# Later routing as single steps in free quarters of eight iterations, in a recurrent mixer with a top-2 mixture of experts

### What is the reference?

```python
xn = _layernorm(x, axis=-1)
# s: the mixer, with its own norm of xn
u = norm(xn) @ in_w + in_b
g, v = jnp.split(u, 2, axis=-1)
v = _causal_dwconv(v, dw_w, dw_b) + _ssm(v, log_decay, mix_w, mix_b)
s = xn + sigmoid(g) * v @ out_w + out_b
# f: the experts
logits = flat_x @ Wr
top_vals, top_idx = jax.lax.top_k(logits, 2)
rw = jax.nn.softmax(top_vals, axis=-1)
h = jax.nn.silu(einsum('nc,ech->neh', flat_x, Wg)) * einsum('nc,ech->neh', flat_x, Wu)
eo = einsum('neh,ehc->nec', h, Wd) * DEPTH_SCALE
f = einsum('ne,nec->nc', combine, eo)      # combine: rw at the two chosen experts
x = x + s * silu(f)
```

### What does the change do?

The two late routings and the three late tables become numbered steps (13 for a choice, 13 for the places, 21 for a table), and each quarter of VectorE that holds no mixer piece takes one or two of them. Each step waits for the one before it at its start and no longer at its end. The places of the fourth stage move from iteration 5 to 6, its table from 6 to 7, and iterations 0 to 7 are unrolled instead of 0 to 6; the scatters of the third and fourth stages begin at quads 6 and 14 instead of 5 and 12. In the head, TensorE makes the logits of the second stage's last sequence ahead of the turn of the next, ScalarE makes the first sequence's z between two weight conversions and calls Silu once before the loop, and the copy of the late logits moves into iteration 0.

```diff
-    LATE_R = 2
-    LATE_COUNT = (16, 40)
-    LATE_T0 = S * ROUTE_B[LATE_R]
-    LATE_ITERS = 7
+    LATE_S = 2
+    LATE_CHOICE, LATE_PLACE, LATE_TABLE = (1, 5), (2, 6), (0, 3, 7)
+    LATE_COUNT = [8 * it for it in LATE_PLACE]
+    LATE_ITERS = 8
+    LATE_T0 = S * B0[LATE_S]
+
+    FREE = (1, 2, 5, 12, 13, 14, 17, 21, 25, 29)
+    CHOICE_STEPS, PLACE_STEPS, TABLE_STEPS = 13, 13, 21
...
-        ROW_QUADS = ((0, (TILE0[1] - 5) // QT), (5, (TILE0[2] - 5) // QT),
-                     (12, (TILE0[3] - 21) // QT))
+        ROW_QUADS = ((0, (TILE0[1] - 5) // QT), (2 * LATE_PLACE[0] + 2, (TILE0[2] - 5) // QT),
+                     (2 * LATE_PLACE[1] + 2, (TILE0[3] - 21) // QT))
...
             expert_hi(6)
+            for j in range(S):
+                make_z(0, j)
             turned(13, 14)
...
             keep_turned(15)
-            act.wait_ge(s_lg, B)
-            act.activation(late_logits, logits[LATE_R][:, LATE_T0 * E:NS * E], ACT.Copy
-                           ).then_inc(s_lgl, 1)
...
+            act.activation(silu_h[:, 0, 0:1], ones_f, ACT.Silu)
+
+            def keep_late_logits():
+                act.wait_ge(s_lg, B)
+                act.activation(late_logits, logits[LATE_S][:, LATE_T0 * E:NS * E], ACT.Copy
+                               ).then_inc(s_lgl, 1)
...
-                    if ends and it in (2, 5) and 4 * k + slot == 1:
-                        weigh((2, 5).index(it) + LATE_R)
+                    if ends and it == 0 and 4 * k + slot == 1:
+                        keep_late_logits()
+                    if ends and it in LATE_PLACE and 4 * k + slot == 5:
+                        weigh(LATE_PLACE.index(it) + LATE_S)
...
+            route = Linked(dve, s_r)
+
+            def step_done(instruction):
+                route(instruction, wait=False)
...
+            def choose(s, n):
...
+                if n == 0 and s >= LATE_S:
                     dve.wait_ge(s_lgl, 1)
...
+                elif n == 0:
+                    dve.wait_ge(s_lg, B0[s + 1])
+                route.wait()
+                if n < 5:
+                    pick(n, lg, max1_m[:, 0:tiles], code[:, :, 0:1], same, first_e)
+                elif n == 5:
+                    step_done(V.scalar_tensor_tensor(out=rest, in0=first_e, scalar=-3e38, in1=lg,
+                                                     op0=ALU.mult, op1=ALU.add))
+                elif n < 11:
+                    pick(n - 6, rest, max2_m[:, 0:tiles], code[:, :, 1:2], same, second_e)
...
+            def table(s, n):
...
+                elif n == 12:
+                    step_done(V.tensor_tensor(out=begun, in0=seg_first[:, low:high]
+                                              .rearrange("p (a m) -> p a m", a=1)
+                                              .to_broadcast([P, tiles, m]),
+                                              in1=tile_no[:, a:end]
+                                              .rearrange("p (i a) -> p i a", a=1)
+                                              .to_broadcast([P, tiles, m]), op=ALU.is_le))
+                elif n == 13:
+                    step_done(V.tensor_tensor(out=begun, in0=begun, in1=seg_step[:, 0:m]
+                                              .rearrange("p (a m) -> p a m", a=1)
+                                              .to_broadcast([P, tiles, m]), op=ALU.mult))
+                elif n == 14:
+                    step_done(V.tensor_reduce(out=place_no[:, 0:tiles], in_=begun, axis=AX.X,
+                                              op=ALU.add))
...
             def late_pieces(it, n):
 
-                if it in (0, 3, 6):
-                    s = (0, 3, 6).index(it) + 1
-                    if n == 1:
-                        number_tiles(s)
-                    elif n == 5:
-                        find_tiles(s)
-                    elif n == 9:
-                        sum_steps(s)
-                    elif n == 13:
-                        keep_tiles(s)
-                elif it in (1, 4):
-                    r = (1, 4).index(it) + LATE_R
-                    if n == 5:
-                        choose_first(r)
-                    elif n == 13:
-                        choose_second(r)
-                elif it in (2, 5):
-                    r = (2, 5).index(it) + LATE_R
-                    if n == 1:
-                        copy_late_counts(r)
-                    elif n == 5:
-                        place_first(r)
-                    elif n == 13:
-                        place_last(r)
+                if it in LATE_PLACE and n == 3:
+                    copy_late_counts(LATE_PLACE.index(it) + LATE_S)
+                if n not in FREE:
+                    return
+                at_, of = FREE.index(n), len(FREE)
+                if it in LATE_CHOICE:
+                    for m in range(CHOICE_STEPS * at_ // of, CHOICE_STEPS * (at_ + 1) // of):
+                        choose(LATE_CHOICE.index(it) + LATE_S, m)
+                elif it in LATE_PLACE and at_ >= 2:
+                    at_, of = at_ - 2, of - 2
+                    for m in range(PLACE_STEPS * at_ // of, PLACE_STEPS * (at_ + 1) // of):
+                        place(LATE_PLACE.index(it) + LATE_S, m)
+                elif it in LATE_TABLE:
+                    for m in range(TABLE_STEPS * at_ // of, TABLE_STEPS * (at_ + 1) // of):
+                        table(LATE_TABLE.index(it) + LATE_S - 1, m)
...
-            logits_of(ROUTE_B[1] + 1, ROUTE_B[2] + 1)
+            logits_of(B0[1] + 1, B0[2] - 1)
+            route_logits(B0[2] - 1)
+            turn(B0[2])
+            logits_of(B0[2], B0[2] + 1)
             count(1)
-            logits_of(ROUTE_B[2] + 1, B)
+            logits_of(B0[2] + 1, B)
...
+                elif c == 0:
+                    pe.wait_ge(s_lgl, 1)
                 project(b, c, 1, s_v)
...
             pe.wait_ge(s_te, 1)
-            pe.wait_ge(s_lgl, 1)
```

### Where does the old version spend its time?

One profiled execution on the slowest core, in us unless ns is written; L12 is line 12 of the kernel. 1 busy time (PEld: TensorE's weight loads), 2 busy tenths in 40 slices (PEclk: granted clock), 3 DMA queues, 4 the chain that ended last, 5 costly groups with the idle time before them and its releaser, 6 DMA issues.

```text
span 665.4 us, 14421 instructions
## 1 busy us (share of the span) xinstructions
PE 591.7 (89%) x3610; PEld 511.6 (77%) x3611; DVE 519.5 (78%) x1165; ACT 402.9 (61%) x901; POOL 386.0 (58%) x352
## 2 busy tenths in 40 slices
PE   1967898989989897989999999999999999999970
PEld 1967787877768685878888889888888878787860
DVE  7769678787978778797888878787888788989535
ACT  3778476475546474565766666666757566564642
POOL 2476767723868768555665656733334344858660
PEclk9999999999989999999999999999999999999995
DMA  8991321211212221111212112211111421555546
GB/s 198 330 261 53 84 66 55 65 37 34 62 58 59 66 55 55 48 53 42 63 45 54 55 49 58 62 34 32 40 32 41 154 72 53 159 157 167 167 148 189
DMA packets 69044, 58.42 MB, mean 88 GB/s; under 512 B 10400, under 2 KB 59680, under 8 KB 68992
## 3 DMA queue, kind: packets, MB, share of 16 engines
q1 hardware_dynamic: 59840, 38.64, 21.7%
q0 software_dynamic: 9152, 19.13, 8.8%
HBM read 33.48 MB, written 24.26 MB: 87 GB/s over the span
## 4 chain that ended last, share of the span: by engine, by line
PE 66%; DVE 21%; issue 5%; ACT 4%; DMA 2%; SPq 0%; DVEq 0%; POOL 0%; ACTq 0%; POOLq 0%
PE bank L1616 14%; PE bank L1432 12%; PE bank L1434 11%; PE bank L1433 11%; PE bank L1606 7%; DVE acc_gates L1248 5%; PE bank L1545 4%; DVE work L1385 2%; DVE vpad L1255 2%; PE bank L1450 2%; PE bank L1575 2%; PE bank L1441 2%; DVE chl L1278 2%; ACT xn L689 1%; ACT work L867 1%
## 5 line engine op out<-in xcount | busy, mean ns | idle before, releaser
L642 POOL DMA_INDIRECT y_tok<-work,to_row x142 | 165.6, 1166 | 167.7 <-ACT work L843 142.8
L603 POOL DMA_INDIRECT sorted_x<-xn,rows x128 | 138.3, 1081 | 49.1 <-issue 38.1
L1248 DVE SCALAR_TENSOR_TENSOR acc_gates<-vpad,params,acc_gates 128x512 f32<-128x512 f32 (+1 forms) x192 | 155.9, 812 | 1.8
L1616 PE MATMUL bank<-dn_w,hid_t 128*128 x1136 | 151.2, 276 | 1.0 <-ACT work L843 0.7
L1616 PEld LDWEIGHTS bank<-dn_w,hid_t 128*128 128x128 f32 x1136 | 138.9, 193 | 1.6 <-issue 1.4
L1432 PE MATMUL bank<-gu_w,xhl 128*128 x284 | 127.2, 448 | 7.3 <-ACT work L867 4.2
L874 ACT ACTIVATE hid_t<-bank 128x512 f32<-128x512 f32 x142 | 84.6, 596 | 79.1 <-PE bank L1606 77.8
L1385 DVE TENSOR_TENSOR work<-work,bank 128x512 f32<-128x512 f32 x142 | 97.3, 685 | 29.8 <-PE bank L1434 16.4
L1434 PE MATMUL bank<-gu_w,xhl 128*128 x284 | 113.4, 399 | 0.0
L1433 PE MATMUL bank<-gu_w,xhl 128*128 x284 | 112.4, 396 | 0.0
L1323 DVE TENSOR_TENSOR xhl<-bank,xhl 128x128 fp32r<-128x128 f32 x142 | 40.7, 287 | 73.3 <-ACT xhl L834 72.8
(11 more groups left out here) (162 smaller groups left out, 910.8 us busy)
## 6 DMA issues: line engine op xcount, KB each, us to landing
work<-sorted_x SPq DMA_DIRECT2D x142, 66.5 KB, 1.9
y<-y_tok SPq DMA_DIRECT2D x12, 512.0 KB, 6.0
xn<-in_L_attn_x_dram SPq DMA_DIRECT2D x8, 512.0 KB, 6.8
y<-in_L_attn_x_dram SPq DMA_DIRECT2D x16, 256.0 KB, 3.3
out_dram<-y SPq DMA_DIRECT2D x12, 256.0 KB, 2.3
y_tok<-work,to_row POOLq DMA_INDIRECT x142
gu_w<-in_L_ffn_Wg_dram SPq DMA_DIRECT2D x8, 256.0 KB, 6.9
gu_w<-in_L_ffn_Wu_dram SPq DMA_DIRECT2D x8, 256.0 KB, 6.5
```

Of the source, the lines that this page charges most:

```text
L603: pool.indirect_dma_start(sorted_x[part_of(b)], bass.IndirectOffsetOnAxis(ap=rows[:, k, t:t + 1], axis=0), records[:, t, :], None).then_in ...
L642: pool.indirect_dma_start(y_tok[0 if t < PT0[1] else 1], bass.IndirectOffsetOnAxis(ap=to_row[:, t:t + 1], axis=0), y_ring[:, t % RING * D: ...
L1248: V.scalar_tensor_tensor(out=a, in0=vpad[:, c, k:k + T], scalar=dww_c[:, c * K + k:c * K + k + 1], in1=a, op0=ALU.mult, op1=ALU.add).then_ ...
L1616: last = mm(banks[YP][:, 0:D], hid_t[:, par, n * P:(n + 1) * P], dn_w[:, bass.ds(w + n * D, D)], start=(n == 0), stop=(n == HB - 1))
```

### How fast was the old version?

| what | before |
|---|---|
| time, median of 3 runs | 668.37 us (667.16 to 668.56) |
| profiled execution: time / span | 667.49 us / 665.4 us |
| TensorE matmul busy | 591.7 us (89%) |
| TensorE weight load busy | 511.6 us (77%) |
| VectorE (DVE) busy | 519.5 us (78%) |
| ScalarE (ACT) busy | 402.9 us (61%) |
| GpSimd (POOL) busy | 386.0 us (58%) |
| chain that ended last, by engine | PE 66%, DVE 21%, issue 5%, ACT 4%, DMA 2% |

### What happened to the run time?

The edit saved 1.6% of the run time.

The changed kernel takes 657.33 us (median of 4 runs, 655.93 to 659.55), the kernel before 667.76 us (4 runs): a ratio of 0.9836, 95% interval 0.9803 to 0.987. The profiled execution took 659.55 us, with a span of 657.5 us. 10.4 us were won, and 22 were forecast; the time lies 0.3 us beyond the upper end of the range.

A forecast was written before the change was run, and what follows sets the result against it. The prediction took a TensorE-VectorE chain, held up by lumps of routing steps, to bound the loop. Its terms: 668.4 - 20 (spreading) - 3.5 (head) + 1 (GpSimd's lag) = 646 us, range 636 to 657.

The forecast's parts named there:

- Spread steps fit into VectorE's free time, for about 20 us: Loop: routing costs about 26.8 us; one or two steps per free quarter mostly fit VectorE's free time, gaining about 20 us.
- What stays exposed are the large table steps, 6 to 7 us with small overruns: Loop: table steps of 1.05 us each, two in one quarter, plus small overruns stay unhidden, about 6 to 7 us.
- The head gives 3.5 us: Ahead of the loop: z off the path and a shorter time before the second count, 3.5 us off the sum.
- The second count of the head: Head: the 1.60 us before the second count shrinks by about 1.5 us.
- z's 1.5 to 2 us: Head: first batch's z (1.27 us) leaves the path from last logits to loop, with a little waiting: 1.5 to 2 us.
- That the Silu table was hidden already: Head: the silu table was already hidden before the change, so no gain was counted for it.
- GpSimd falls behind, for about 1 us: Third-stage scatters, four quads instead of five: GpSimd lags 8 us per iteration for two iterations, about 1 us lost.
- the ring of y tiles: Output ring should nearly absorb GpSimd's lag; strongest way to slower: it fills and stalls tiles, about 672 us (slower: 0.05).
- Ten row scatters to a quad as the reason for the lag: Experiments' rival at tile 48: ten scatters per quad, not eight, cause the wait; undone, time falls 10 us or more.

### Why the time fell by 10 us and not by 22

The main cause: the routing steps were hidden to about the extent forecast, but the gain made TensorE reach tile 48 before GpSimd had scattered that tile's rows, and that one iteration gave 14.6 us back. When TensorE came to tile 48, the first that needs the rows of the third routing stage, the changed kernel was 24.4 us ahead of the one before; it then waited 11.1 us for that tile's load, and the iteration of eight tiles took 50.04 us. With 16 of GpSimd's scatters of results left out, 12 of them ahead of that load, it took 35.44. Leaving the same scatters out of the kernel before left that iteration as it was (33.79 against 33.82 us), since there TensorE arrived after GpSimd was done.

Point by point:

- **Spread steps fit into VectorE's free time, for about 20 us.** The size came out, in part by luck. The five iterations for which it was worked out took 180.5 us before; in the changed kernel they take 164.4, with the one at tile 48 counted at the 35.44 us that it takes when the load isn't late: 16.1 us less. Another 4.4 us were won in iterations that the sum didn't count, between the loop's first half input and the first output product behind it (51.56 us instead of 55.93).
- **What stays exposed are the large table steps, 6 to 7 us with small overruns.** Wrong in its place, and too small: 164.4 us against the 153.8 of five iterations without routing leaves 10.7. The iteration with the large table took 31.34 us, 0.9 over the 30.45 of one without routing. The places cost 5 us an iteration instead, twice (35.59 and, undisturbed, 35.44). Two things stand there, as the traces read: the copy of the counts, which holds the bank of the turned input until VectorE gets to it, and ScalarE's Sigmoid of the weights, with a table load on either side. The copy on VectorE, the turn that waits for it on TensorE, and the two loads, from the timelines of iteration 2:

```profile
131.38 0.48 DVE L1055 COPY y<-bank 128x320 f32<-128x320 f32 x1
```

```profile
131.95 0.30 PE L1618 MATMUL bank<-ident,work 128*128 128x128 f32 x1 [1.82 <-issue]
```

```profile
135.02 1.28 ACT L708 ACT_TABLE_LOAD   x1
136.31 0.35 ACT L708 ACTIVATE xn<-y 128x20 f32<-128x20 f32 x2
...
137.56 1.28 ACT L873 ACT_TABLE_LOAD   x1
```

  The wait of 1.82 us is TensorE's for the copied counts, and the change itself brought it in: it put the copy two quarters later, behind a tap of 2.10 us. Before, the copy was out of the way when TensorE came to the same turn, which didn't wait:

```profile
136.01 0.48 DVE L1037 COPY y<-bank 128x320 f32<-128x320 f32 x1
```

```profile
136.67 0.29 PE L1575 MATMUL bank<-ident,work 128*128 128x128 f32 x1
```

  In iteration 6 the wait was 1.61 us. The loads delay the Silu of tile 18, for which VectorE idles 1.21 us and TensorE 0.65; these the kernel before had as well (VectorE 1.22 us). What each is worth was not run.
- **The head gives 3.5 us.** Right in size: with the three changes of the head undone the kernel took 661.06 us, 3.7 more, and the loop's first half input came at 73.38 us instead of 70.06; against the kernel before (72.40) it is 2.3 us. The second count of the head starts at 42.45 us instead of 44.72, 2.3 us earlier where 1.5 were forecast, and the loop's input is no further ahead, so z's 1.5 to 2 us don't show in these two traces; the two were not run apart. That the Silu table was hidden already was right but for 0.2 us: with its load ahead of it the loop's first Silu starts 2.89 us behind the first half input (75.29 - 72.40), and without it 2.71 (72.77 - 70.06). On ScalarE's tables, the Trainium skill ("ScalarE: Activation LUTs", "What ACT_TABLE_LOAD costs") puts one load at about 1283 ns; the 1.28 us of the loads shown above agree.
- **GpSimd falls behind, for about 1 us.** This is the step that failed: the term measured 14.6 us. The lag was forecast from 29 instructions an iteration at 1.33 us, and what it would hit was taken to be the ring of y tiles. The ring held up nobody: from 150 to 305 us the list of waits of ScalarE, which fills it, names TensorE and VectorE alone. The deadline that came first was another: the rows and the 8 blank rows of the third stage have to land before tile 48 can load. The lag was counted up to the row scatters only, without the blanks (10.2 us from 249.40 to 259.61) and the wait for landing ahead of them (4.18 us). Nor did I set the end of GpSimd's whole run (40 scatters of rows, 12 of the tiles' results y, a bias, the wait and the blanks) against TensorE's new time for the tiles 24 to 47, 93.4 us (157.21 to 250.62). The run takes 88.6 us, but it begins only when the y of tile 23 is out, 13.8 us behind the output product with which TensorE comes to tile 24 (171.01 against 157.21). The last blank row had landed at 260.91 us and the load of tile 48 at 263.64, and TensorE was ready for it at 252.57: that is the wait of 11.1 us. Before, the routing itself slowed TensorE enough to leave about 12 us.
- **Ten row scatters to a quad as the reason for the lag.** Not the reason: begun a quad earlier, with eight to a quad, the kernel took 655.7 us, 1.6 less, and still waited 7.8 us. GpSimd works without a pause either way. Begun earlier it waits for the places until 163.61 us and then has four more y scatters and a bias in its run, so that it ends only 2.4 us earlier. With the blank rows put ahead of the wait for the rows' landing the kernel took 654.59 us, 2.7 less.

The terms as the two traces have them: 667.5 in the profiled execution before, - 2.3 for the head, - 4.4 ahead of the first output product, - 16.1 in the five iterations, + 14.6 at tile 48, + 0.5 in the iteration behind it, which now holds the last table, gives 659.8 us, against 659.55 in the profiled execution after; the median after is 657.33.

What it means for the parts of the change: gains ahead of tile 24 reach the end, as those of the head did, since they bring GpSimd's run forward. Gains between tile 24 and tile 48 hardly do: with the routing steps put back into lumps in two iterations there, TensorE came to tile 48 9.8 us later, and the kernel took 658.51 us, only 1.2 more (2.2 by the ratios to the kernel before).

### What carries over to other kernels?

Before pricing a gain on the bottleneck engine, list what the others must have done by given tiles, and set each engine's whole run up to that point against the new, shorter time; an engine that was "off the critical path" by 12 us is on it once 24 are won ahead of it. Count a run to its last dependent, here blank rows and their landing, and not to its bulk. And look in which stretch a gain is made: one that lies behind the start of such a run and ahead of its deadline is waited away.

### What did the runs show of the hardware?

TensorE's clock made the wait dearer. The timeline in windows around tile 48 (stretch, length, busy PE, PEld, DVE, ACT, POOL, PEclk, DMA, GB/s):

```profile
245.00:252.00 7.00, 7.00 (x51) 6.32 (x50) 5.56 (x11) 3.64 (x8) 2.51 (x3) 1.00 0.08 22
252.00:264.00 12.00, 0.89 (x7) 0.56 (x6) 0.00 (x0) 0.00 (x0) 9.38 (x11) 0.61 0.17 53
264.00:269.00 5.00, 5.00 (x18) 4.02 (x18) 2.53 (x10) 1.31 (x4) 3.78 (x5) 0.56 0.45 119
269.00:274.00 5.00, 3.70 (x28) 3.25 (x26) 5.00 (x7) 3.29 (x7) 4.51 (x4) 1.00 0.31 82
274.00:279.00 5.00, 4.67 (x19) 3.95 (x20) 2.93 (x7) 2.13 (x5) 2.65 (x3) 0.66 0.14 43
```

After 11.1 us without work the granted clock is 0.56 on average from 264 to 269 us, mostly the lower of its two levels (1.2 and 2.4 GHz); it is back at 1.00, and falls again, to 0.66, behind a wait of only 1.61 us at 274 us. In iteration 2 a wait of 1.82 us, with no long one shortly ahead of it, left the clock at 1.00. The iteration lost 14.6 us for a wait of 11.1, and the slower stretches fit the other 3.5: the two tile steps in them, the first and the third of the iteration, take 5.83 and 5.18 us, and with the 16 scatters left out, at a clock of 1.00, 3.53 and 3.58, which is 3.9 us less. No run held the clock apart. The Trainium skill ("TensorE: Matmul & The Clock Gate", "Part 1: The HAM clock gate (the "warmup" mystery)") says that the throttled state is the default and activity releases it; these rows agree.

Copies of 6.29 MB in all within DRAM, issued on ScalarE's queue ahead of the loop to fill rows that an experiment left unwritten, held up the loads of the first tiles on SyncE's queue (66.5 KB each). From 55 to 115 us these landed in 23.5 us (median), where they take 2.1 in the changed kernel, and TensorE waited 20.1 us for one.
